# Causal attention on one core: projections in one stream, one ring of three PSUM banks, maxima five units ahead

## The diff under test

All 32 projections of Q and K run first, two at a time through pairs of banks; Q and K of all groups are kept. All that VectorE reads from PSUM afterwards (maxima, rows, V, the output projection) goes through one ring of three banks, numbered as jobs in one order for both engines. The maxima run five units ahead of the scores, and within a group their tiles come in the order 0, 3, 2, 1. In a unit the values now stand ahead of the second pair of scores, and ScalarE reads the finished numerator one unit earlier, behind the exponentials of t = 1. Some tiles move to another buffer.

```diff
-        C_RING, C_LAG = 3, 2
-        MAX_BANKS, O_BANK, MISC_BANK = (4, 5), 6, 7
-
+        C_RING, C_LAG, C_AHEAD = 3, 2, 5
+        O_BANK, JOB_BANKS = 6, (4, 5, 7)
+        FIRST_UNIT, LAST_UNIT = -C_AHEAD, CU + C_LAG - 1
+
+        c_q = raw[:, 1600:5696].bitcast(F16).rearrange("p (c s) -> p c s", c=NG)
...
-        def proj_bank(i):
-
-            return i if i < 4 else MISC_BANK
+        def proj_banks(i):
+
+            return slice(2 * (i % 4), 2 * (i % 4) + 2)
+
+        def max_tile(m):
+
+            G, i = divmod(m, T)
+            return G, (0, 3, 2, 1)[i]
+
+        def v_unit(s):
+            b, rest = divmod(s + 10, 16)
+            return b if rest == 0 and b < NB and s > FIRST_UNIT else 0 if s == FIRST_UNIT else None
+
+        def out_unit(s):
+            b, rest = divmod(s - 26, 16)
+            return b if rest == 0 and 0 <= b < NB else None
+
+        def row_unit(s):
+            G, t = divmod(s, T)
+            return G + 1 if t == T - 1 and 0 <= G + 1 < NG else None
+
+
+
+        job_no, job_kind = {}, []
+        for s in range(FIRST_UNIT, LAST_UNIT + 1):
+            for kind, n in (("v", v_unit(s)), ("max", s + C_AHEAD), ("row", row_unit(s)), ("out", out_unit(s)),
+                            ("max", s + C_AHEAD)):
+                if n is not None and (kind != "max" or n < CU):
+                    job_no.setdefault((kind, n), len(job_kind))
+                    job_kind += [(kind, n)] * (2 if kind == "max" else 1)
+        job_no["out", NB - 1] = len(job_kind)
+        job_kind += [("out", NB - 1)]
+
+        def job_index(kind, n, j=0):
+
+            first = job_no[kind, n]
+            return first + j + sum(k[0] != "max" for k in job_kind[first:first + 4] if j >= 2)
...
+            def bank_of(k):
+
+                if k >= 3:
+                    kind, n = job_kind[k - 3]
+                    if kind == "out":
+                        pe.wait_ge(x_done, at[p] + n + 1)
+                    else:
+                        pe.wait_ge(c_job_read, sum(other[0] != "out" for other in job_kind[:k - 2]))
+                return JOB_BANKS[k % 3]
+
             def project(i):
-                G, w = i // 2, (cq_w, ck_w)[i % 2]
-                g = G % GROUPS
-                nc.tensor.matmul(P[:, proj_bank(i), :], w[:, 128 * g:128 * g + 128], xn[:, G // GROUPS, :],
-                                 start=True, stop=True).then_inc(c_proj_ready, 1)
+                w, G0 = (cq_w, ck_w)[i % 2], 2 * (i // 2)
+                if i >= 4:
+                    pe.wait_ge(c_parts_done, i - 3)
+                for u in range(2):
+                    g = (G0 + u) % GROUPS
+                    ins = nc.tensor.matmul(P[:, 2 * (i % 4) + u, :], w[:, 128 * g:128 * g + 128], xn[:, G0 // GROUPS, :],
+                                           start=True, stop=True)
+                ins.then_inc(c_proj_ready, 1)
...
-            def maxima(G, t, j):
-                n = (G * T + t) * 4 + j
-                g, lo, w = G % GROUPS, 32 * j, 128 * (t + 1)
-                if t == 0 and j == 0:
-                    pe.wait_ge(c_parts_done, 2 * G + 2)
-                if n >= 2:
-                    pe.wait_ge(c_max_done, n - 1)
-                nc.tensor.matmul(P[:, MAX_BANKS[n % 2], 0:w], c_q[lo:lo + 32, g, 128 * t:w], c_k[lo:lo + 32, g, 0:w],
-                                 start=True, stop=True).then_inc(c_s_ready, 1)
+
+            def maxima(m, j):
+                G, t = max_tile(m)
+                lo, w = 32 * j, 128 * (t + 1)
+                bank = bank_of(job_index("max", m, j))
+                nc.tensor.matmul(P[:, bank, 0:w], c_q[lo:lo + 32, G, 128 * t:w], c_k[lo:lo + 32, G, 0:w],
+                                 start=True, stop=True).then_inc(c_job_ready, 1)
 
             def rows(G):
 
-                pe.wait_ge(c_max_done, 16 * (G + 1))
+                k = job_index("row", G)
+                bank = bank_of(k)
+                last = job_index("max", T * G + T - 1, 3)
+                pe.wait_ge(c_job_read, sum(other[0] != "out" for other in job_kind[:last + 1]))
                 for t in range(T):
-                    ins = nc.tensor.matmul(P[:, MISC_BANK, 128 * t:128 * t + 128], c_nm[:, G % 2, t, :],
+                    ins = nc.tensor.matmul(P[:, bank, 128 * t:128 * t + 128], c_nm[:, G % 2, t, :],
                                            ident_h[:, :], start=True, stop=True)
-                ins.then_inc(c_rows_ready, 1)
-
-            def scores(G, t, pair):
-                g, w = G % GROUPS, S - 128 * t
-                u = 2 * (G * T + t) + pair
+                ins.then_inc(c_job_ready, 1)
+
+            def scores(n, pair):
+                G, t = divmod(n, T)
+                w = S - 128 * t
+                u = 2 * n + pair
                 if t == 0 and pair == 0:
-                    pe.wait_ge(c_q_done, G + 1)
+                    row = job_index("row", G)
+                    pe.wait_ge(c_job_read, sum(other[0] != "out" for other in job_kind[:row + 1]))
                 if u >= 2:
                     pe.wait_ge(c_exp_done, u - 1)
                 for i, bank in enumerate(st_banks(pair)):
                     lo = 32 * (2 * pair + i)
-                    ins = nc.tensor.matmul(P[:, bank, 0:w], c_k[lo:lo + 32, g, 128 * t:128 * t + 128],
+                    ins = nc.tensor.matmul(P[:, bank, 0:w], c_k[lo:lo + 32, G, 128 * t:128 * t + 128],
                                            c_qm[lo:lo + 32, G % 2, 128 * t:S], start=True, stop=True)
                 ins.then_inc(c_st_ready, 1)
 
...
-            for i in range(4):
+                nc.tensor.matmul(P[:, bank, :], c_wo, c_attn, start=True, stop=True).then_inc(c_job_ready, 1)
+
+            for i in range(NG):
                 project(i)
-            project_values(0)
-            for t in range(T):
-                for j in range(4):
-                    maxima(0, t, j)
-            pe.wait_ge(c_v_done, 1)
-            rows(0)
-            for G in range(NG):
-                b, g = G // GROUPS, G % GROUPS
-                for t in range(T):
-                    scores(G, t, 0)
-                    if G + 1 < NG:
-                        maxima(G + 1, t, 0)
-                        maxima(G + 1, t, 1)
-                    scores(G, t, 1)
-                    if G + 1 < NG:
-                        maxima(G + 1, t, 2)
-                        maxima(G + 1, t, 3)
-                    if t < 2 and G + 2 < NG:
-                        if t == 1:
-                            pe.wait_ge(c_parts_done, 2 * (G + 2) + 1)
-                        project(2 * (G + 2) + t)
-                    if t == 2 and g == 1 and b + 1 < NB:
-                        pe.wait_ge(c_parts_done, 2 * (G + 2) + 2)
-                        project_values(b + 1)
-                    if t == 2 and g == 2 and b >= 1:
-                        pe.wait_ge(c_parts_done, min(2 * (G + 2) + 2, 2 * NG))
-                        project_out(b - 1)
-                    if t == 3 and G + 1 < NG:
-                        pe.wait_ge(c_parts_done, min(2 * (G + 2) + 2, 2 * NG))
-                        if g == 1 and b + 1 < NB:
-                            pe.wait_ge(c_v_done, b + 2)
-                        if g == 2 and b >= 1:
-                            pe.wait_ge(x_done, at[p] + b)
-                        rows(G + 1)
-                    if G * T + t >= C_LAG:
-                        values(G * T + t - C_LAG)
-            for n in range(CU - C_LAG, CU):
-                values(n)
+            pe.wait_ge(c_parts_done, NG)
+            for s in range(FIRST_UNIT, LAST_UNIT + 1):
+                if 0 <= s < CU:
+                    scores(s, 0)
+                if v_unit(s) is not None:
+                    project_values(v_unit(s))
+                if s + C_AHEAD < CU:
+                    maxima(s + C_AHEAD, 0)
+                    maxima(s + C_AHEAD, 1)
+                if row_unit(s) is not None:
+                    rows(row_unit(s))
+                if out_unit(s) is not None:
+                    project_out(out_unit(s))
+                if 0 <= s - C_LAG < CU:
+                    values(s - C_LAG)
+                if 0 <= s < CU:
+                    scores(s, 1)
+                if s + C_AHEAD < CU:
+                    maxima(s + C_AHEAD, 2)
+                    maxima(s + C_AHEAD, 3)
...
-            for i in range(4):
+            for i in range(NG):
                 high(i)
             for G in range(NG):
                 b, g = G // GROUPS, G % GROUPS
                 for t in range(T):
-                    if t == 2 and G >= 1:
-                        unnormalised(G - 1)
                     exponent(G, t, 0)
                     exponent(G, t, 1)
-                    if t < 2 and G + 2 < NG:
-                        high(2 * (G + 2) + t)
+                    if t == 1 and G >= 1:
+                        unnormalised(G - 1)
                     if t == 2 and g == 1 and b >= 1:
                         reciprocal(b - 1)
             unnormalised(NG - 1)
```

(131 more changed lines are left out.)

## The program it belongs to

```python
Q = to_heads(x @ Wq); K = to_heads(x @ Wk); V = to_heads(x @ Wv)
scores = jnp.einsum('bhqd,bhkd->bhqk', Q, K) * scale
scores = jnp.where(causal_mask, -1000000.0, scores)
weights = jax.nn.softmax(scores, axis=-1)
attn = jnp.einsum('bhqk,bhkd->bhqd', weights, V).reshape(b, s, D_OUT)
return attn @ Wo + bo
```

## Baseline

| what | before |
|---|---|
| median of 3 runs | 1824.5 us (1812.26 to 1825.84) |
| profiled execution | 1820.38 us, span 1818.6 us |
| granted TensorE clock, mean of the span | 0.828 of full speed |
| TensorE (PE) busy | 1337.1 us (74%) |
| VectorE (DVE) busy | 1054.3 us (58%) |
| ScalarE (ACT) busy | 884.1 us (49%) |
| GpSimd (POOL) busy | 887.9 us (49%) |

### Its profile

One profiled execution on the slowest core, in us unless ns is written; L12 is line 12 of the kernel. 1 busy time (PEld: TensorE's weight loads), 2 busy tenths in 40 slices (PEclk: granted clock), 3 DMA queues, 4 the chain that ended last, 5 costly groups with the idle time before them and its releaser, 6 DMA issues.

```text
span 1818.6 us, 26333 instructions
## 1 busy us (share of the span) xinstructions
PE 1337.1 (74%) x8496; PEld 646.0 (36%) x8496; DVE 1054.3 (58%) x1936; ACT 884.1 (49%) x1625; POOL 887.9 (49%) x734
## 2 busy tenths in 40 slices
PE   3666552978999999999719767709878877764396
PEld 1112131873223222232308743408732122113286
DVE  5988972755766657664437654535455455535253
ACT  5766431545665656655405425408533444443283
POOL 3777834642756657667065560165611122123584
PEclk8898865988999999999859988959975567766599
DMA  9999012239998000000212210012200000110223
GB/s 259 122 155 79 0 58 59 74 98 189 86 180 3 1 1 1 1 1 1 94 57 71 60 42 0 6 57 77 85 9 17 19 25 20 27 32 19 59 79 100
DMA packets 237532, 105.63 MB, mean 58 GB/s; under 512 B 107618, under 2 KB 229090, under 8 KB 236388
## 3 DMA queue, kind: packets, MB, share of 16 engines
q1 hardware_dynamic: 227428, 83.45, 31.6%
q0 software_dynamic: 9984, 20.60, 3.4%
HBM read 35.79 MB, written 68.21 MB: 57 GB/s over the span
## 4 chain that ended last, share of the span: by engine, by line
PE 59%; DVE 13%; POOL 10%; issue 9%; ACT 4%; DMA 3%; SPq 1%; POOLq 0%; ACTq 0%; DVEq 0%
PE P L480 12%; PE P L1255 7%; POOL s_slots L1047 5%; PE P L1239 5%; POOL WK L365 4%; DVE WK L1880 3%; PE P L1730 3%; PE P L1681 3%; PE P L896 2%; PE P L1697 2%; PE P L1214 2%; PE P L1242 2%; PE P L917 2%; PE P L895 2%; PE P L897 2%
## 5 line engine op out<-in xcount | busy, mean ns | idle before, releaser
L1053 POOL DMA_INDIRECT s_outs<-WK x184 | 208.8, 1135 | 153.6 <-ACT WK L969 117.9
L1390 POOL TENSOR_TENSOR WK<-WK 128x1024 f32<-128x1024 f32 x96 | 234.9, 2447 | 49.5 <-ACT WK L1340 49.1
L1430 DVE TENSOR_REDUCE y<-P 128x2 f16<-128x1024 f32 x128 | 157.3, 1229 | 121.9 <-PE P L1214 121.9
L1047 POOL DMA_INDIRECT s_slots<-WK x128 | 125.5, 980 | 110.7 <-DVE WK L788 74.2
L480 PE MATMUL P<-WK,w_hl 128*128 128x256 f16 (+1 forms) x1380 | 174.3, 281 | 3.7 <-issue 1.0
L1858 POOL TENSOR_SCALAR_AFFINE_SELECT WK<-WK 128x256 f32<-128x256 f32 x128 | 51.8, 408 | 243.6 <-ACT WK L1803 241.7
L1340 ACT ACTIVATE WK<-P 128x512 f32<-128x512 f32 x256 | 138.9, 595 | 61.3 <-PE P L1242 60.8
L365 POOL TENSOR_TENSOR WK<-WK 128x512 f32<-128x512 f32 x64 | 129.8, 2030 | 52.7 <-DVE WK L407 45.0
L1803 ACT ACTIVATE WK<-P 128x1024 f32<-128x1024 f32 (+3 forms) x128 | 84.1, 706 | 134.3 <-PE P L1717 133.6
L480 PEld LDWEIGHTS P<-WK,w_hl 128*128 (+1 forms) x1380 | 133.7, 106 | 30.3 <-issue 13.1
L1880 DVE CUSTOM_DVE_ANT_0 WK<-P,WK 128x128 bf16<-128x128 f32 (+3 forms) x256 | 114.8, 488 | 50.8 <-PE P L1697 47.4
(11 more groups left out here) (262 smaller groups left out, 2858.7 us busy)
## 6 DMA issues: line engine op xcount, KB each, us to landing
s_slots<-blank SPq DMA_DIRECT2D x4, 10270.0 KB, 74.5
WK<-s_slots SPq DMA_DIRECT2D x92, 130.0 KB
WK<-s_outs SPq DMA_DIRECT2D x32, 256.0 KB, 5.0
c_bounce<-WK SPq DMA_DIRECT2D x16, 256.0 KB, 2.0
s_outs<-WK POOLq DMA_INDIRECT x184
s_slots<-WK POOLq DMA_INDIRECT x128, 2.3
raw<-in_f_up SPq DMA_DIRECT2D x1, 2048.0 KB, 7.5
raw<-in_f_down SPq DMA_DIRECT2D x1, 2048.0 KB, 11.9
```

The source lines that it names most:

```text
L1047: nc.gpsimd.indirect_dma_start(s_slots[q], bass.IndirectOffsetOnAxis(ap=s_pos[:, t, i:i + 1], axis=0), rows_u[:, t, i, :], None).then_inc( ...
L1053: nc.gpsimd.indirect_dma_start(s_outs, bass.IndirectOffsetOnAxis(ap=blk_u[:, slot, t, TOK_SLOT:TOK_SLOT + 1], axis=0), s_o[:, ring, t, :], ...
L1390: nc.gpsimd.tensor_tensor(a_sum[:, g % 2, :, :], first, a_pt[:, m % PBUF, :, :], ALU.add)\
L1430: nc.vector.tensor_reduce(out=a_nm[:, g % 2, t, 0:65:64], in_=P[:, 0:2, :], op=ALU.max, axis=AX.X, negate=True).then_inc(a_max_done, 1)
```

## Forecast, written ahead of the run

The prediction took the causal stage to be bound by a chain alternating between TensorE and VectorE, neither alone. It summed 1824.5 - 12 (projections) - 30 (third bank and lead) = 1782 us, with 1748 to 1812 us in 8 of 10 cases.

## Timing with the edit

Faster: a run takes 2.9% less time than it did.

| what | before | after |
|---|---|---|
| median | 1821.19 us (1812.26 to 1825.84, 4 runs) | 1764.64 us (1764.24 to 1769.3, 4 runs) |
| ratio, 95% interval | | 0.9708 [0.9673, 0.9743] |
| profiled span | 1818.6 us | 1767.5 us |
| TensorE busy | 1337.1 us | 1314.4 us |
| VectorE busy | 1054.3 us | 1047.6 us |

The kernel became 2.9% faster, by 57 us from median to median, while no engine lost more than 23 us of busy time. The source views of the two kinds of matmul that bound the stage (ns min/median/max, first and last start in us) give its two parts after the change: the projections L1724, and the second-pass score matmuls L1764, whose first and last start bound the loop.

A forecast was written before the change was run, and what follows sets the result against it.

The forecast's parts named there:

- The projections, forecast at -12 us: Causal stage: moving all projections into one dense stream ahead of the loop was to save a net 12 us.
- The front was counted at +36 us: Ahead of the loop: 28 more projections, mostly at the high clock, were to add 36 us.
- The loop was counted at -48 us: In the loop: 48 us of projections were to leave the chain, with the evictions that hold up the maxima.
- The hand-over, forecast at -30 us: TensorE and VectorE in the loop: third bank and five-unit lead save half of 47.8 + 14.3 us of waits, -30 us.
- The way to a slower end: Causal stage: low-clock stream (+57 us), half the loop's 48 us back, banks bringing nothing: about 1857 us; slower by over 1% 0.06.
- the forecast of 42 us: Whole kernel: the gain forecast from the projections (-12 us) and the hand-over (-30 us) together.

## Afterwards

### Why the prediction was right in its direction and short in its size

Three words first. The front is the stretch from the first projection to the first second-pass score; the loop runs from there to the last such score; the loop's chain is the sequence of work and waits that ended last in it.

**The main cause.** Most of the gain is the hand-over of maxima between TensorE and VectorE. With the ring of three banks, the lead of five units and the new unit order, but the projections left in the loop, the kernel took 1782 us: 0.9823 of before, 37 of the 57 us by the medians. VectorE's reading of the maxima fell from 58 to 18 us of the loop's chain, while TensorE's busy time (213.6 and 210.7 us) and the clock (0.62 and 0.63) of the loop stayed. The projections in front alone brought 0.5% (0.9951, 1806 us), and adding the hand-over to them brought another 41 us. The two gains together fall 0.7% short of the whole, which is no more than the intervals of the three ratios leave open (the first alone is 0.9759 to 0.9888), so it isn't shown that the two need each other.

**The projections, forecast at -12 us: the net was about right, by two errors that cancel, which is luck.** Alone they brought 9 us by the ratio, 13 us by the medians; on top of the hand-over 18 us (1782 to 1765 us). The front was counted at +36 us and grew by 24: the stream ran at a median of 592 ns a pass, 30.8 us for all 32 in the changed kernel, where a pass in the loop had a median of 1061 ns. The loop was counted at -48 us, all that the projections held of the chain, and gave back 39. In fact 70 us left the chain, since VectorE's and ScalarE's evictions of the projections (21 us), which the forecast named without a price, went too; and some 28 us came back: the matmuls on V grew from 57 to 71 us of it and those of the maxima from 41 to 55 us. A row on the chain isn't free time; what ran beside it moves up. The clock added to that: the loop's mean fell from 0.62 to 0.54 without the dense projections, and the 512-column matmuls on V went from 810 to 1047 ns.

**The hand-over, forecast at -30 us: the mechanism was right, the size too small; it measured 37 to 41 us.** The forecast took half of two of TensorE's waits for VectorE, 47.8 us ahead of the maxima and 14.3 us ahead of the rows, and the half was a guess. After the change they are 22.9 and 3.3 us, 36 us less, and with the projections left in the loop the first is 9.2 us. These two rows are not the whole exchange. Going from three banks to two (28 us slower) changes their sum by less than 5 us (26.2 to 30.8 us), while the waits of the weight loads ahead of the maxima grew from 65.0 to 83.1 us, VectorE's waits from 56.4 to 72.2 us, and TensorE's busy time in the loop from 164.4 to 185.8 us at a lower clock. The chain, where VectorE's maxima held 58 us of the loop, would have been nearer: with the projections left in the loop it lost 40 us of them and the kernel 37. That is said in hindsight, and not in general: in the changed kernel they still hold 43 us.

**Bank and lead.** The prediction lumped the two in one term, and the runs only partly take them apart. With the projections in front in all, the ratio is 0.9951 with neither; 0.9859 with the ring of three alone; 0.9890 with the lead and the new unit order, but two banks for everything, one fewer than before; and 0.9708 with both. That looks as if each needed the other, but the matmuls on V stand at the end of the unit in the first two and in its middle in the last two. With them at the end and three banks, the old lead gave 1789 us and the new one, with the rows and the output projection moved too, 1743 us: 46 us, the largest step measured. With the old lead the rows wait 21.1 us, instead of 3.3 us in the changed kernel, for maxima that were just issued.

**The way to a slower end** (1857 us) needed the stream at the low clock, a loop that gives back only half of its 48 us because the projections had filled gaps, and three banks that bring nothing. The first didn't happen (592 ns a pass, a mean clock of 0.90 over the stream), the second did in part (39 us given back), and the third didn't.

**What the prediction didn't see.** The new place of the matmuls on V, ahead of the second pair of scores, costs 1.0%: with them back at the end of the unit the ratio is 0.9612. So the forecast of 42 us came as near to 57 us as it did also because this loss hid a part of the gain. And the other tile order isn't needed: with tiles 0, 1, 2, 3 the ratio is 0.9697.

What stays open: the lead and the place of the rows were only undone together, so the share of each isn't separated. Nor is it shown how much of the steps between the kernels with the projections in front is waiting, and how much is the loop's clock, which went from 0.51 to 0.67 among them. ScalarE's read of the finished numerator, listed among the changes as one unit earlier, stands in both kernels between the exponentials of t = 1 and t = 2, so it has no part in this.

### What to carry to other kernels

When two engines hand tiles back and forth through few PSUM banks, pool the banks into one ring in a common order and start the producer earlier than the consumer of its result needs; here the ring alone brought 0.9%, and the lead with the order around it 46 us on top. To size such a term, look at the two engines' share of the chain and at the waits of both, the weight loads included, not only at the empty time of one of them. When a dense piece is taken out of a loop, look at what runs beside it: that moves onto the chain, and the loop's clock can fall.

### What the runs showed of the hardware that was not expected

The granted clock of the loop changed with what stood in it. The same matmul on V over 512 columns took 810 ns on average while dense 128-row fp32 projections ran between, and 1047 ns without them, though the one over 384 columns took 848 and 823 ns; the loop's mean granted clock was 0.62 and 0.54. In the changed kernel with V at the end of the unit it was 0.67 without any projection, by the window of its loop; the 512-column matmul on V still took 1004 ns there:

```profile
1376.20:1551.60 175.40, 150.66 (x1070) 42.43 (x1070) 116.41 (x497) 101.12 (x147) 54.62 (x129) 0.67 0.13 34
```

```profile
L1778 PE MATMUL P<-WK 128*32 128x512 f32 x128 | 29.2, 1004 | 0.7 <-issue 0.7
```

So of two loops without the dense projections the shorter had the higher clock (175.4 us at 0.67, 197.5 us at 0.57 in the changed kernel); which led to the other isn't shown, and the mean of a loop doesn't tell how fast one kind of matmul in it runs. The projections' stream ahead of the loop ran at a median of 592 ns a pass in every kernel that had it.
